# Source counts moved into the first SAGE sum, low one-hots moved to ScalarE, and the edge softmax cut into eight column parts

**Trace summary.** One profiled execution on the slowest core, in us unless ns is written; L12 is line 12 of the kernel. 1 busy time (PEld: TensorE's weight loads), 2 busy tenths in 40 slices (PEclk: granted clock), 3 DMA queues, 4 the chain that ended last, 5 costly groups with the idle time before them and its releaser, 6 DMA issues. The chain is left out here.

```text
span 14221.5 us, 252461 instructions
## 1 busy us (share of the span) xinstructions
PE 7891.1 (55%) x51671; PEld 6965.8 (49%) x51873; DVE 6877.9 (48%) x20273; ACT 4798.8 (34%) x17674; POOL 7844.0 (55%) x8160
## 2 busy tenths in 40 slices
PE   5777777774444444444446785666663078444443
PEld 4666666664444334443335664555553077343333
DVE  6777777774222222222226987555553866322222
ACT  4666666662000000000001003777774066222222
POOL 3555555555777776777770004777774000677776
PEclk8888888886666666666668997666665599666666
DMA  2111111111222222222222112444448165222222
GB/s 64 51 51 51 50 50 52 49 52 48 52 52 52 52 52 56 52 52 52 52 52 53 49 49 81 126 124 125 126 125 88 16 159 144 52 52 52 52 52 57
DMA packets 909112, 950.67 MB, mean 67 GB/s; under 512 B 387359, under 2 KB 648444, under 8 KB 908796
## 3 DMA queue, kind: packets, MB, share of 16 engines
q0 software_dynamic: 260128, 534.29, 14.1%
q1 hardware_dynamic: 648924, 415.72, 12.6%
HBM read 813.60 MB, written 135.81 MB: 67 GB/s over the span
## 5 line engine op out<-in xcount | busy, mean ns | idle before, releaser
L559 POOL DMA_INDIRECT sum_sage_rows<-tabH,sum_sage_index_stage x3232 | 3049.3, 943 | 1170.7 <-issue 997.8
L448 PE MATMUL sum_sage_acc<-sum_sage_rows,sum_sage_onehot 128*128 128x130 f32 (+1 forms) x8000 | 1705.3, 403 | 2353.1 <-DMA sum_sage_rows<-tabH,sum_sage_index_stage 2353.1
L448 PEld LDWEIGHTS sum_sage_acc<-sum_sage_rows,sum_sage_onehot 128*128 128x128 f32 x8000 | 1602.5, 308 | 2462.2 <-issue 2460.4
L930 POOL DMA_INDIRECT mlp_ga<-tabA,mlp_index_stage x1616 | 1621.1, 1003 | 1491.1 <-ACT mlp_index_stage L1019 1031.7
L559 POOL DMA_INDIRECT sum_gcn_rows<-tabX,sum_gcn_index_stage x1616 | 1532.4, 948 | 1258.5 <-SPq L545 740.4
L1703 POOL DMA_INDIRECT sorted_edges<-sort_record,sort_rank x1616 | 1569.1, 971 | 572.7 <-issue 461.7
L418 DVE TENSOR_TENSOR sum_sage_onehot<-sum_sage_local_keys,sum_sage_iota_row 128x512 f32<-128x512 f32 x1000 | 678.9, 687 | 2235.0 <-PE sum_sage_acc L448 2218.5
L448 PE MATMUL sum_gcn_acc<-sum_gcn_rows_scaled,sum_gcn_onehot 128*128 128x128 f32 x4000 | 853.4, 403 | 1206.2 <-ACT sum_gcn_rows_scaled L581 1206.2
L448 PEld LDWEIGHTS sum_gcn_acc<-sum_gcn_rows_scaled,sum_gcn_onehot 128*128 128x128 f32 x4000 | 801.6, 308 | 1258.1 <-issue 1256.8
L581 ACT ACTIVATE sum_gcn_rows_scaled<-sum_gcn_rows,kept_one_w 128x128 f32<-128x128 f32 x1616 | 494.0, 388 | 1497.3 <-DMA sum_gcn_rows<-tabX,sum_gcn_index_stage 1497.3
L418 DVE TENSOR_TENSOR sum_gcn_onehot<-sum_gcn_local_keys,sum_gcn_iota_row 128x512 f32<-128x512 f32 x500 | 339.5, 687 | 1183.3 <-PE sum_gcn_acc L448 1176.2
(11 more groups left out here) (398 smaller groups left out, 15886.0 us busy)
## 6 DMA issues: line engine op xcount, KB each, us to landing
sum_attention_values<-sorted_edges SPq DMA_DIRECT2D x101, 1024.0 KB
mlp_target_rows<-dst_row SPq DMA_DIRECT2D x202, 256.0 KB, 3.3
sum_sage_rows<-tabH,sum_sage_index_stage POOLq DMA_INDIRECT x3232
query_sums_target_rows<-dst_row SPq DMA_DIRECT2D x202, 256.0 KB, 3.1
sort_target_rows<-dst_row SPq DMA_DIRECT2D x202, 256.0 KB
sort_source_rows<-src_row SPq DMA_DIRECT2D x202, 256.0 KB
sort_low_rows<-src_low_row SPq DMA_DIRECT2D x202, 256.0 KB
mlp_ga<-tabA,mlp_index_stage POOLq DMA_INDIRECT x1616
```

Of the source, the lines that this page charges most:

```text
L448: pe.matmul(self.acc[:, bank, 0:self.width], self.onehot[:, j, :], row(j), start=j == 0, stop=j == S - 1).then_inc(self.product_done, 1)
L559: pool.indirect_dma_start(data[:, q, j, 0:C], None, source, bass.IndirectOffsetOnAxis(ap=stage[:, q, j:j + 1], axis=0),).then_inc(landed[q ...
L930: pool.indirect_dma_start(ga[:, p, j, :], None, tabA, bass.IndirectOffsetOnAxis(ap=stage[:, p, j:j + 1], axis=0),).then_inc(landed[p], 16)
```

**Timings so far.**

| what | value |
|---|---|
| time, median of 3 | 14221.81 us (14217.4 to 14231.29) |
| profiled execution | 14223.18 us, span 14221.5 us |
| stage `query_sums` | 7570 to 8684 us of the span, VectorE busy 975 us |
| sort by source | 8684 to 10905 us, GpSimd busy 1623 us |
| the 49 key placements at the head of the sort | 8690.00 to 8757.3 us; the first record scatter follows at 8757.63 |
| softmax | 10905 to 11375 us |
| wait of VectorE for the loads at the head of the softmax | 159.1 us (the loads are issued at 10905.8, VectorE starts at 11045.5) |
| reciprocals in the softmax | 10.25 us each, four |

**Task.**

```python
# L1: two SAGE layers; the sum over edges of the rows of the sources, by target
summed = segment_sum(x[src], dst, n)
...
# L2: attention, four heads
q_agg  = segment_sum(h_q[col], row, n)          # queries summed by source
scores = leaky(x @ Wk.T)[row] * q_agg[col]
mx = segment_max(scores, row, n)[row]
ex = exp(scores - mx)
sm = segment_sum(ex, row, n)[row]
alpha = (ex / (sm + 1e-08)).mean(axis=1)
h_prime = segment_sum(alpha[:, None] * (x @ Wl.T + bl)[col], row, n)
```

**Patch.** The counts leave `query_sums`: the first SAGE sum makes them beside its own work, with one-hots in f16, the low one on ScalarE by |iota - low| and relu(1 - x), the high one on VectorE, and eight more matmuls per unit on TensorE. In `query_sums` four columns are left, the low one-hot moves to ScalarE in the same form, the prefix sums move ahead of the loop, and GpSimd, which was idle there, places the key rows of the nodes. The softmax loads in eight parts of 202 columns with two buffers and scans each part as it lands; maxima and sums are scanned once without carries, and the carries are taken in at the end with masks of the first and the last run of a partition.

```diff
 class Scatter:
-    def tensor(self, pe, first, at, row, wait_row):
+    def tensor(self, pe, first, at, row, wait_row, meanwhile=None):
...
         pe.sem_inc(self.unit_done, 2)
+        if meanwhile is not None:
+            meanwhile()
...
+class SourceCounts:
...
+    def vector(self, dve, u, p):
+        if not peeled(u):
+            dve.wait_ge(self.counted, u - 1)
+        dve.tensor_tensor(self.high[:, p, :, :], bcast(self.high_digit[:, bass.ds(u * S, S)], self.z.A),
+                          bcast_mid(self.tiles[:], S), ALU.is_equal).then_inc(self.high_ready, 1)
+    def scalar(self, act, u, p):
+        if opening(u):
+            act.wait_ge(self.digits_ready, 1)
...
+        for j in range(S):
+            ins = act.activation(self.spread[:, j, :], self.z.iota[:], ACT.Abs, bias=self.less_low[:, bass.ds(u * S + j, 1)])
...
+        act.activation(self.low[:, p, :, :], self.spread[:], ACT.Relu, bias=self.z.ones[:, 0:1], scale=-1.0
+                       ).then_inc(self.low_ready, 1)
+    def tensor(self, pe, u, p):
+        pe.wait_ge(self.high_ready, u + 1)
+        pe.wait_ge(self.low_ready, u + 1)
+        for j in range(S):
+            ins = pe.matmul(self.acc[:], self.low[:, p, j, :], self.high[:, p, j, :], start=False, stop=False)
+        ins.then_inc(self.counted, 1)
...
 def segment_sum(...)
-                    unit_pairs(act, z.NS, z.A, (lambda i: beside.fetch(act, i), None), (indices, 0),
-                               (lambda i: beside.copy(act, i), None), (indices, 1))
+                    unit_pairs(act, z.NS, z.A, (lambda i: beside.fetch(act, i), None), (indices, 0), (low_onehots, 0),
+                               (lambda i: beside.copy(act, i), None), (indices, 1), (low_onehots, 1))
...
 def query_sums(...)
-    F = 5
+    F = 4
...
+                pool.wait_ge(places_ready, 1)
+                pool.wait_ge(cleared, 16)
+                for a in range(A):
+                    pool.indirect_dma_start(key_start, bass.IndirectOffsetOnAxis(ap=z.key_place[:, a:a + 1], axis=0),
+                                            node_keys[:, a, :], None).then_inc(keys_placed, 16)
...
-                    dve.tensor_tensor(low[:, p, :, :], bcast(z.srcLow[:, cols], P), bcast_mid(z.iota[:], S),
-                                      ALU.is_equal).then_inc(onehots, 1)
...
+                    for j in range(S):
+                        ins = act.activation(spread[:, j, :], iota[:], ACT.Abs, bias=z.less_low[:, bass.ds(u * S + j, 1)])
...
+                    act.activation(low[:, p, :, :], spread[:], ACT.Relu, bias=z.ones[:, 0:1], scale=-1.0
+                                   ).then_inc(low_ready, 1)
...
 def edge_softmax(...)
+                for c in range(PARTS):
+                    if c >= 2:
+                        sp.wait_ge(read, c - 1)
+                    part(c)
...
+                def columns(c):
+                    a, b = c * Q, (c + 1) * Q
...
+                        link(dve.tensor_tensor_scan(total[:, h, a:b], pen_prev[:], scores[:, h, a:b],
+                                                    -BIG if c == 0 else total[:, h, a - 1:a], ALU.add, ALU.max))
...
+                for h in range(H):
+                    for d, pen in enumerate((pen_next, weight)):
+                        link(dve.scalar_tensor_tensor(out=total[:, h, :], in0=pen[:], scalar=carry[:, d, h:h + 1],
+                                                      in1=total[:, h, :], op0=ALU.add, op1=ALU.max))
+                    link(dve.tensor_tensor(scores[:, h, :], scores[:, h, :], total[:, h, :], ALU.subtract))
+                    dve.sem_inc(less_max, 1)
+                for h in range(H):
+                    dve.wait_ge(powers_ready, h + 1)
+                    link(dve.tensor_tensor_scan(total[:, h, :], same_prev[:], scores[:, h, :], 0.0, ALU.mult, ALU.add))
+                    link(dve.tensor_tensor(total[:, h, :], total[:, h, :], last_of[:], ALU.mult))
+                    link(dve.tensor_tensor_scan(total[:, h, ::-1], same_next[:, ::-1], total[:, h, ::-1], 0.0, ALU.mult,
+                                                ALU.add))
...
```

More of the change, by code:

```diff
@@ L507, in add, with __init__, start_vector, start_tensor @@
             dve.tensor_tensor(self.tile(self.z.H, i), self.psY[:], self.bias[:], ALU.add).then_inc(self.summed, 1)
+class SourceCounts:
+    def __init__(self, nc, z, m):
+        self.z = z
+        self.key, self.digit = m.sb("source_key", [P, z.T], I32), m.sb("source_digit", [P, z.T], I32)
+        self.high_digit, self.less_low = m.sb("source_high", [P, z.T]), m.sb("source_less_low", [P, z.T])
+        self.spread = m.sb("low_spread", [P, S, P], F16)
+        self.low, self.high = m.sb("low_onehot", [P, 2, S, P], F16), m.sb("high_onehot", [P, 2, S, z.A], F16)
+        self.tiles, self.acc = m.psum("tiles_row", [P, z.A]), m.psum("counts", [P, z.A])
+        self.links, self.digits_ready = m.sem("digit_links"), m.sem("digits_ready")
+        self.spreads, self.low_ready, self.high_ready = m.sem("spreads"), m.sem("low_ready"), m.sem("high_ready")
+        self.counted, self.acc_ready = m.sem("counted"), m.sem("acc_ready")
+    def start_vector(self, dve):
+        link = Link(dve, self.links)
+        link(dve.tensor_scalar(self.tiles[:], self.z.tile_base[:], -1.0 / P, None, ALU.mult))
+        link(dve.tensor_copy(self.key[:], self.z.srcF[:]))
+        link(dve.tensor_scalar(self.digit[:], self.key[:], 7, None, ALU.arith_shift_right))
+        link(dve.tensor_copy(self.high_digit[:], self.digit[:]))
+        link(dve.tensor_scalar(self.key[:], self.key[:], P - 1, None, ALU.bitwise_and))
+        dve.tensor_scalar(self.less_low[:], self.key[:], -1.0, None, ALU.mult).then_inc(self.digits_ready, 1)
+    def vector(self, dve, u, p):
[6 more added lines that the diff above has]
+            act.wait_ge(self.digits_ready, 1)
+        else:
+            act.wait_ge(self.low_ready, u)
+        for j in range(S):
+            ins = act.activation(self.spread[:, j, :], self.z.iota[:], ACT.Abs, bias=self.less_low[:, bass.ds(u * S + j, 1)])
+        ins.then_inc(self.spreads, 1)
+        act.wait_ge(self.spreads, u + 1)
+        if not peeled(u):
+            act.wait_ge(self.counted, u - 1)
+        act.activation(self.low[:, p, :, :], self.spread[:], ACT.Relu, bias=self.z.ones[:, 0:1], scale=-1.0
+                       ).then_inc(self.low_ready, 1)
+    def start_tensor(self, pe):
+        pe.matmul(self.acc[:], self.z.zero16[:, 0:P], self.z.zero_wide[:, 0:self.z.A], start=True, stop=False)
+    def tensor(self, pe, u, p):
[4 more added lines that the diff above has]
+        ins.then_inc(self.counted, 1)
+    def finish_tensor(self, pe):
+        pe.matmul(self.acc[:], self.z.zero16[:, 0:P], self.z.zero_wide[:, 0:self.z.A], start=False, stop=True
+                  ).then_inc(self.acc_ready, 1)
+    def finish_vector(self, dve):
+        dve.wait_ge(self.acc_ready, 1)
+        dve.tensor_copy(self.z.counts[:], self.acc[:])
@@ L542, in segment_sum @@
         beside = TileLinear(nc, z, m, *linear) if linear is not None else None
+        counts = SourceCounts(nc, z, m) if count_sources else None
         bias, bias_in = m.sb("residual_bias", [P, C]), m.sem("bias_in")
@@ L609, in _ @@
                 scatter.start_vector(dve)
+                if counts is not None:
+                    counts.start_vector(dve)
                 def sums(g, q):
+                    if counts is not None:
+                        counts.vector(dve, g, q)
                     scatter.vector(dve, g * S, g * 4)
@@ L617, in _ @@
                 scatter.finish_vector(dve)
+                if counts is not None:
+                    counts.finish_vector(dve)
             @block.tensor
@@ L621, in _ @@
                 scatter.start_tensor(pe)
+                if counts is not None:
+                    counts.start_tensor(pe)
                 def products(g, q):
@@ L634, in _ @@
                                (lambda i: beside.product(pe, i), None), (products, 1))
+                if counts is not None:
+                    counts.finish_tensor(pe)
 def in_rounds(eng, body, count, n):
@@ L1558, in _ @@
                 dve.wait_ge(consts, 5)
-                dve.wait_ge(rows_set, 1)
+                dve.wait_ge(prefix_ready, 1)
+                link(dve.tensor_copy(total[:], ps[:, 1, :]))
+                link(dve.tensor_tensor_scan(cum[:], one_a[:], total[:], 0.0, ALU.mult, ALU.add))
+                link(dve.tensor_tensor(cum[:], cum[:], total[:], ALU.subtract))
+                link(dve.tensor_tensor(z.first[:], cum[:], ps[:, 0, :], ALU.add))
+                link(dve.tensor_scalar(none[:], z.counts[:], 0.0, None, ALU.is_equal))
+                link(dve.tensor_tensor(spare[:], spare[:], z.first[:], ALU.subtract))
+                link(dve.tensor_tensor(spare[:], spare[:], none[:], ALU.mult))
+                link(dve.tensor_tensor(spare[:], spare[:], z.first[:], ALU.add))
```

(110 more changed lines are left out.)

252 lines of the change are left out of this document (85 added, 167 removed).

**Outcome.** The kernel now needs 2.7% less time.

The kernel takes 13832.99 us (13830.68 to 13837.57, three runs) where it took 14221.81: a ratio of 0.9726, 95% interval 0.9704 to 0.9748, or 389 us less. The forecast was 13805 us.

The account below looks back on a forecast made before the run. VectorE, ScalarE and TensorE close together were to bound the query stage, gather issue the SAGE sums. Savings of 280 (query), 147 (softmax), 10 (sort) and 4 (query tail), less 20 (SAGE), give 421 us less: 13805 us, range 13725 to 13910.

Parts of the forecast that it names:

- 284 us less: Query stage: 280 us less from 3.9 us per unit over 202 units, plus 4 for the stage's tail.
- the 0.44: Query stage, VectorE: dropping a fifth of the 2.20 us product saves 0.44 us per unit.
- ScalarE at 3.7 us per unit: Query stage: ScalarE makes the low one-hot in eight steps of 0.305 us and one of 1.15, 3.7 with handshakes.
- 147 us less forecast: Softmax: loading in parts hides first scans, one scan per reduction; stage falls from 470 to about 320 us.
- 160 were forecast: Softmax: about 160 us of work left behind the last loaded part, 41 of them unchanged reciprocals.
- 10 us forecast: Sort, paced by GpSimd: 49 key placements leave its head, first ranks come soon after, so 10 us less.
- 20 us more forecast: SAGE sums, paced by gather issue: counts fit the gaps; later second index copy and slower gathers cost 20 us.
- The danger named as the way to slower: SAGE sums: ScalarE's 3.6 us of one-hots hold up every unit's index copies, 725 us more; slower by over 0.2%: 0.04.

Follow-up runs that it names:

- the two-column product: Changed kernel with the query-stage product over two columns of four, sums of the queries of two heads left out: 13835.59 us against 14209.21, ratio 0.9734.

**Why the prediction came near, and which step was wrong.**

**The main cause.** 232 of the 389 us come from one move: the low one-hots of the query stage went from VectorE, which set the pace there, to ScalarE, which did nothing there. VectorE's step per unit of eight columns fell from 5.32 to 4.18 us, by 1.14, the time that one low one-hot took in its queue; 202 units make 230 us. With the one-hot alone put back on VectorE and all else as in the changed kernel, the kernel took 14044.0 us against 14209.2 for the kernel before, 223 us more than the changed kernel by the ratios, and the stage was as long as it had been.

**The query stage was forecast at 284 us less and gave 232: the wrong term.** The prediction took 1.22 us per unit for the low one-hot and 0.44 for the product that loses its fifth column off a step of 5.3 us, and, as three engines then came close together, set the unit at 3.9 us. Of the two terms the 0.44 was the wrong one: it was worth nothing. The product did become shorter (2.20 to 1.79 us), but the step did not gain from it. VectorE's next instruction, the lookup one-hot, starts 2.3 or, in every second unit, 2.6 to 2.9 us after the product started, whatever the product's length: with the product at 0.97 us, 1.79 us and 2.20 us the kernel took 0.9734, 0.9726 and 0.9721 of the time of the kernel before, one and the same within the intervals of 0.002. What fills that time is mostly a load of three loop bounds from SBUF into registers; with that load done twice the time from a product to the next lookup grew by 1.49 us and the kernel by 261 us. VectorE's sequencer, which reads its instructions, does it while the product computes: in the trace a load starts 0.1 to 0.6 us after its product. So before the change a product of 2.20 us hid the load, and a shorter one only uncovers it. The sum of busy times (975 us of 1114) had looked like a unit full of work; 0.4 us of each product had been lying over a wait of the same length.

The Trainium skill, "Runtime: NRT & Kernel Launch", section "Instruction fetch mechanics", puts a TENSOR_LOAD at some 200 ns per register. By that three registers would be an estimated 0.6 us. The trace shows 0.75 us for the load alone, and the measurement decides here; the rest of the 1.49 us is the six register instructions behind it.

**ScalarE at 3.7 us per unit: near.** It takes 2.17 us for the eight activations |iota - low| and 1.15 for the relu that makes the one-hots of them, about 3.55 us from unit to unit where it isn't held up, and waits 166 us for TensorE in the stage. It isn't what sets the pace, but is 0.6 us from it. The Trainium skill, "ScalarE: Activation LUTs", section "What ACT_TABLE_LOAD costs", gives an activation with a pointer bias 280 ns and 0.833 ns per column, with about 93 ns of overlap; by that 128 columns are an estimated 387 ns, and the trace agrees with 382.

**The softmax: 147 us less forecast, 148 measured, and for the reasons given.** The loads stay at the same pace (140 us from the first load of a part to the work on the eighth, and 140 us for the whole before), the first scans run under them, and 159 us lie behind the last part, where 160 were forecast. With one load buffer in place of two the stage was 56 us longer in the profile and the kernel 72 us slower: that part of the gain, 40 to 50%, is work hidden under loads. Besides, VectorE is busy 231 us in the stage and not 308.

**The sort: 10 us forecast, 12 measured.** The 49 key placements, 67 us of GpSimd, left the head of the sort, but the first record was ready only 56 us into the stage, and GpSimd now idles until then, so that its record scatters start 17 us earlier and not 67. This is read from the traces; no run was made for it.

**The SAGE sums: 20 us more forecast, 5 measured.** GpSimd's gathers set the pace at 0.944 us and 0.31 of issue, with or without the counts: 3051.5 us busy against 3049.3. ScalarE went from 208 to 910 us of work in there and stayed off the path, where the program hands on the indices of a unit ahead of its one-hots. The danger named as the way to slower (one-hots holding up the indices, 725 us) did not come: waits for the index copies are 41 us against 42. The 5 us are lost at the start: the ninth gather starts 16.3 us after the first and not 10.0, by three slower gathers and a wait of 4.7 us for the second index copy. Behind it the stage loses nothing more. This too is from the traces alone.

**The total** is nearer to the forecast than its largest term, because the SAGE sums cost 15 us less than was set aside for them and the untouched stretch ahead of them was 6 us shorter in the profile after. The first was a cautious guess and the second chance; neither was foreseen.

**What to carry to other kernels.**

An engine that is 88% busy, as VectorE was in the query stage, is not paced by its busy time alone: look at what lies between the end of one instruction and the start of the next, and at whether that gap is counted from the end or from the start. Here the sequencer's load of loop bounds and its branches ran beside the product issued ahead of them, so a product shorter than these 2.3 to 2.9 us gained nothing, while taking out the low one-hot, which lay beside no such load, gained all of its 1.14 us. Work moved to an idle engine gained what it took in the queue of the engine that set the pace, and cost 5 us in the SAGE sums, where ScalarE does it behind the hand-offs that others wait for.

**What the runs showed that was not expected.**

- Loading three loop bounds into VectorE's registers, with the register instructions behind it, adds 1.49 us per unit, more than any computing instruction there but the product.
- Every second unit has 0.6 us more between product and lookup (2.26 and 2.86 us), in step with the end of the loop over pairs of units. With the product at 2.20 us in the changed kernel the longer time was 2.62 and not 2.86. It was 2.62 as well with the product at 1.79 us and the low one-hot back on VectorE, so it does not go by the product's length. In the trace the difference lies ahead of the load: behind the loop's branch it starts 0.64 us after the product in the changed kernel and 0.42 us after it in those two. Why is left open.
- With the columns of TensorE's products halved by the two-column product, its granted clock fell from 0.97 to 0.63 (7660 to 8400 us), and TensorE was as busy as before (648 us of 740 against 639).
